# Reordering low parts and statistics in attention, and four weight buffers in routing

### What does this kernel compute?

```python
# attention: 8 query heads, 4 key/value heads of 128, causal, rotary
q, k = q * cos + _rotate_half(q) * sin, k * cos + _rotate_half(k) * sin
attn = softmax(where(causal, -inf, einsum('bhtd,bhsd->bhts', q, k) * scale))
out = einsum('bhts,bhsd->bhtd', attn, v) @ Wo
# feed-forward: a shared expert, and 2 of 8 routed experts for each token
shared = silu(xf @ shared_w1.T) * (xf @ shared_w2.T) @ shared_w3.T
scores = sigmoid(xf @ router_w.T)
_, top_idx = top_k(scores + expert_bias, 2)
gates = scores * one_hot(top_idx, 8).sum(axis=-2)
h1, h2 = split(einsum('td,ehd->teh', xf, w12), 2, axis=-1)
routed = einsum('teh,edh->td', silu(h1) * h2 * gates[:, :, None], w3)
# the whole
x = x + layernorm(attention(layernorm(x)))
x = x + layernorm(shared + routed)
```

### What does the change do?

In attention, pair 1 of every batch but the first makes the third unit's high part (pT_high) before the fourth unit's normalise. On VectorE, the statistics of the next batch's rows (pair 0) move behind the second unit's low part and the fourth unit's inverse; of the second layer norm's statistics (pair 2), tile 2 stays ahead of that low part and tile 3 with the aggregate goes behind it. In the routing phase the weights pass through four buffers in place of two; the two new ones are the arrays of the running sums, which are free once the tiles are named (semaphore `named`). The order of SyncE's loads and stores is changed to suit, and each unit's weight is split on ScalarE behind the unit's gate and high part, where it stood ahead of them.

```diff
@@ attention, ScalarE
                         normalise(b, p, 2)
                         kq_next(1)
                         exponentials(b, p, 3)
+                        pT_high(b, p, 2)
+                        normalise(b, p, 3)
                     else:
                         normalise(b, p, 2)
                         pT_high(b, p, 1)
                         exponentials(b, p, 3)
                         kq_next(1)
-                    normalise(b, p, 3)
+                        normalise(b, p, 3)
                     v_next(0)
                     v_next(1)
                     if p == 2 and last:
                         early_high(0)
-                    pT_high(b, p, 2)
+                    if p != 1 or first:
+                        pT_high(b, p, 2)
@@ attention, VectorE
                     row_max(b, p, 3)
+                    if p == 2 and not first:
+                        x2_statistics(b - 1, (2,))
+                    pT_low(b, p, 1)
+                    if p == 2 and not first:
+                        x2_statistics(b - 1, (3,))
+                    inverse(b, p, 3)
                     if p == 0 and not last:
                         ln_statistics(b + 1, (1, 2, 3))
-                    if p == 2 and not first:
-                        x2_statistics(b - 1, (2, 3))
-                    pT_low(b, p, 1)
-                    inverse(b, p, 3)
@@ shared_ffn, ScalarE
-        def scalar(act, j, q, nth, first_, last, split_at, between=lambda m: None, keep_before=None):
+        def scalar(act, j, q, nth, first_, last, split_at, between=lambda m: None, keep_before=None,
+                   behind=lambda m: None):
             for m in range(units):
                 between(m)
+                work.silu(act, j, m)
+                work.high(act, j, m)
+                behind(m)
                 if m == split_at and not last:
                     work.split_x_high(act, j + 1, 1 - q, nth + q)
-                work.silu(act, j, m)
-                work.high(act, j, m)
@@ split_weights: n % 2 becomes n % count, with count = 4
-            wait_if_any(sp, low, n - 1)
-            sp.dma_start(shape(stage[:, n % 2, :]), src).then_inc(loaded[n % 2], 16)
+            wait_if_any(sp, low, n - count + 1)
+            sp.dma_start(shape(stages[n % count]), src).then_inc(loaded[n % count], 16)
@@ routing_phase
+        named = sem("named")
+        stages = [stage[:, n] for n in range(2)] + [a[:].rearrange("p t e -> p (t e)") for a in sums]
+        load_w, split_high, split_low, w_low = split_weights(sem, expert_w, stages)
@@ routing_phase, SyncE
-                elif j in (SPLIT, SPLIT + 1):
-                    rows = 3 + (j - SPLIT) * 4
-                    if j == SPLIT:
-                        load_rows(rows)
-                    load_w(sp, numbers[done + 2:done + 4])
-                    shared.store(sp, j - 1)
-                    for n in range(1, 4):
-                        load_rows(rows + n - (j - SPLIT))
-                        load_w(sp, numbers[done + 2 + 2 * n:done + 4 + 2 * n])
+                elif j == SPLIT:
+
+                    sp.wait_ge(named, 1)
+                    load_w(sp, numbers[2:5])
+                    load_rows(3)
+                    shared.store(sp, j - 1)
+                    load_w(sp, numbers[5:6])
+                    load_rows(4)
+                    load_w(sp, numbers[6:8])
+                    load_rows(5)
+                    load_w(sp, numbers[8:11])
+                    load_rows(6)
+                elif j == SPLIT + 1:
+                    load_w(sp, numbers[11:12])
+                    shared.store(sp, j - 1)
+                    load_w(sp, numbers[12:14])
+                    load_rows(7)
+                    load_w(sp, numbers[14:15])
+                    load_rows(8)
+                    load_w(sp, numbers[15:16])
+                    load_rows(9)
@@ routing_phase, ScalarE
-                shared.scalar(act, j, q, nth, False, last, 4, lambda m: split_high(act, to_split(j, m)))
+                shared.scalar(act, j, q, nth, False, last, 4, behind=lambda m: split_high(act, to_split(j, m)))
@@ routing_phase, VectorE: the end of name_tiles
-                step(dve.tensor_copy(tile_expert[:], tile_acc[:, (NE - 1) % 2, :]))
+                dve.tensor_copy(tile_expert[:], tile_acc[:, (NE - 1) % 2, :]).then_inc(named, 1)
```

More of the change, by code:

```diff
@@ L1248, in by_twos, with split_weights @@
         slot_work(count - 2 + q, q, count // 2, False, q == 1)
-def split_weights(sem, loads, stage):
-    loaded = [sem("weights_loaded0"), sem("weights_loaded1")]
+def split_weights(sem, loads, stages):
+    count = len(stages)
+    loaded = [sem(f"weights_loaded{n}") for n in range(count)]
     high, low = sem("weights_high"), sem("weights_low")
@@ L1265, in make_high @@
             src, split, shape = loads[n]
-            act.wait_ge(loaded[n % 2], 16 * (n // 2 + 1))
-            act.activation(split(HI), shape(stage[:, n % 2, :]), ACT.Copy).then_inc(high, 1)
+            act.wait_ge(loaded[n % count], 16 * (n // count + 1))
+            act.activation(split(HI), shape(stages[n % count]), ACT.Copy).then_inc(high, 1)
     def make_low(dve, numbers):
@@ L1272, in make_low @@
             dve.wait_ge(high, n + 1)
-            dve.tensor_tensor(split(LO), shape(stage[:, n % 2, :]), split(HI).bitcast(F32),
+            dve.tensor_tensor(split(LO), shape(stages[n % count]), split(HI).bitcast(F32),
                               ALU.subtract).then_inc(low, 1)
@@ L1367, in routing_phase @@
         x_rows = xn2.rearrange("b (i p) c -> b p i c", p=P)
-        load_w, split_high, split_low, w_low = split_weights(sem, expert_w, stage)
+        named = sem("named")
+        stages = [stage[:, n] for n in range(2)] + [a[:].rearrange("p t e -> p (t e)") for a in sums]
+        load_w, split_high, split_low, w_low = split_weights(sem, expert_w, stages)
         units = HID // P
@@ L1409, in work @@
             def work(j, q, nth, first_, last):
-                done = (j - SPLIT) * units
                 if j == PLACE:
```

### What did one profiled run look like?

How to read it: one execution, slowest core, us unless ns; L and a number is a source line. 1 busy time by engine, 2 the same in 40 slices (tenths; PEclk the granted TensorE clock), 3 DMA queues, 4 the chain that set the end, 5 groups by cost and what they waited for, 6 DMA issues and landing times. The chain is left out here.

```text
span 2279.6 us, 46120 instructions
## 1 busy us (share of the span) xinstructions
PE 2193.0 (96%) x13698; PEld 1894.6 (83%) x13699; DVE 1430.2 (63%) x3461; ACT 1439.1 (63%) x3612; POOL 937.5 (41%) x940
## 2 busy tenths in 40 slices
PE   5999999999999999999999989989999999999998
PEld 3888888888888888888888877878888888888887
DVE  5677777777777777777777666653344444456665
ACT  4777777777787787777778764343345555544443
POOL 3444454444454454445444411377400000077764
PEclk9999999999999999999999999999999999999999
DMA  4222323323332332232232331375333333356663
GB/s 127 75 73 72 101 69 83 101 62 81 97 83 66 95 97 74 74 98 72 78 101 64 107 111 48 133 253 185 113 96 105 104 104 105 97 150 171 143 167 79
DMA packets 184369, 234.41 MB, mean 103 GB/s; under 512 B 20337, under 2 KB 141042, under 8 KB 184306
## 3 DMA queue, kind: packets, MB, share of 16 engines
q1 hardware_dynamic: 164098, 192.16, 29.6%
q0 software_dynamic: 20208, 41.44, 7.0%
HBM read 89.87 MB, written 93.32 MB: 80 GB/s over the span
## 5 line engine op out<-in xcount | busy, mean ns | idle before, releaser
L1029 POOL TENSOR_TENSOR kq_all<-shared_result,kq_all 128x512 fp32r<-128x512 f32 x192 | 247.5, 1289 | 405.5 <-ACT kq_all L556 400.5
L1023 POOL TENSOR_TENSOR shared_result<-gate_hidden,wq_in 128x512 f32<-128x512 f32 x192 | 250.2, 1303 | 223.0 <-DMA wq_in<-rope_s 197.4
L385 PE MATMUL bank<-kq_all 128*128 128x512 f32 (+3 forms) x1536 | 326.2, 336 | 12.0 <-POOL kq_all L1029 11.8
L358 PE MATMUL bank<-rows_T,shared_w_split 128*128 128x512 f32 x1152 | 316.1, 410 | 5.8 <-DVE shared_w_split L768 5.8
L563 ACT ACTIVATE probs<-bank,neg_max 128x512 f32<-128x512 f32 (+3 forms) x512 | 267.8, 530 | 72.2 <-DVE neg_max L774 69.7
L768 DVE TENSOR_TENSOR pT<-bank,pT 128x512 fp32r<-128x512 f32 (+3 forms) x512 | 230.5, 481 | 114.4 <-ACT pT L556 113.6
L411 PEld LDWEIGHTS bank<-pT,v_split 128*128 128x128 f32 x1536 | 242.7, 189 | 50.0 <-DVE pT L768 15.9
L572 ACT ACTIVATE probs<-probs,row_inv 128x512 f32<-128x512 f32 (+3 forms) x512 | 265.8, 560 | 13.6 <-DVE row_inv L782 12.9
L411 PE MATMUL bank<-pT,v_split 128*128 128x512 f32 (+3 forms) x1536 | 266.4, 323 | 1.6 <-DVE pT L768 1.2
L556 ACT ACTIVATE pT<-bank 128x512 fp32r<-128x512 f32 (+3 forms) x512 | 201.7, 434 | 105.0 <-PE bank L397 102.1
L385 PEld LDWEIGHTS bank<-kq_all 128*128 128x128 f32 x1536 | 238.7, 192 | 33.8 <-issue 18.1
(11 more groups left out here) (166 smaller groups left out, 4081.0 us busy)
## 6 DMA issues: line engine op xcount, KB each, us to landing
wq_in<-rope_s SPq DMA_DIRECT2D x384, 128.0 KB, 2.3
expert_rows<-filler SPq DMA_DIRECT2D x136, 128.0 KB, 2.0
rows_T<-expert_rows SPq DMA_DIRECT2D x136, 128.0 KB, 2.0
expert_results<-e_y SPq DMA_DIRECT2D x136, 128.0 KB, 1.7
x_in<-_attn_hidden_states_dram SPq DMA_DIRECT2D x16, 512.0 KB, 4.1
x_res<-_attn_hidden_states_dram SPq DMA_DIRECT2D x16, 512.0 KB, 5.5
out_dram<-yn SPq DMA_DIRECT2D x16, 512.0 KB, 3.5
xn<-wkv_in SPq DMA_DIRECT2D x16, 512.0 KB, 3.0
```

Of the source, the lines that this page charges most:

```text
L358: mm = pe.matmul(bank[:], w[:, a, k, head * D:(head + 1) * D], xnT[:, c, k, :], start=(n == 0), stop=(n == 3 * KC - 1))
L385: pe.matmul(bank[:, c0:c0 + keys], kq[:, p % 2, 1 + h, a, i * P:(i + 1) * P], kq[:, p % 2, 0, c, 0:keys], start=(n == 0), stop=False)
L1023: pool.tensor_tensor(roped[:, r, :], rope_c[:, r, :], rope_swapped[:, r, :], ALU.add).then_inc(rope_sum, 1)
L1029: pool.tensor_tensor(kq[:, parity, j, LO, :], roped[:, r, :], kq[:, parity, j, HI, :].bitcast(F32), ALU.subtract).then_inc(kq_lo, 1)
```

### How fast was the old version?

| | us |
|---|---|
| time, median of 3 (2283.93 to 2285.23) | 2284.48 |
| time of the profiled execution | 2281.53 |
| span of the profiled execution | 2279.6 |
| TensorE matmuls busy (PE) | 2193.0 (96%) |
| TensorE weight loads busy (PEld) | 1894.6 (83%) |
| VectorE busy (DVE) | 1430.2 (63%) |
| ScalarE busy (ACT) | 1439.1 (63%) |
| GpSimd busy (POOL) | 937.5 (41%) |

### What was expected?

TensorE, busy for 96% of the span, was taken to set the end, so only its waits could be won: 2284.5 - 16 (attention) - 9 (routing) = 2259.5 us. Predicted 2260 us, range 2252 to 2271 us.

### What happened to the run time?

The edit saved 0.63% of the run time.

The changed kernel took 2268.6 us (median of 4 runs, 2267.4 to 2271.8) and the kernel before 2284.2 us (4 runs, 2282.7 to 2285.2): 15.6 us less, a ratio of 0.9937 with a 95% interval of 0.9925 to 0.9948. The span of the profiled execution fell by 14.4 us, from 2279.6 to 2265.2 us. Two marks in both traces split it. The first is the wait of 0.35 us at the gate and hidden matmuls of the shared expert, where attention is nearly over: it stands at 1351.6 us before and at 1347.0 after. The second is the first matmul of the experts phase: 1651.6 us before and 1637.8 after. So attention gave 4.5 us, the routing phase 9.2 us (300.0 to 290.8 us), and what follows 0.6 us.

The account below looks back on a forecast made before the run.

Parts of the forecast that it names:

- The routing phase, forecast 9 us: Routing phase: with three loads ahead and splits behind gate and high part, 9 of TensorE's 9.8 us of waits go.
- the forecast said of the last loads: Routing phase: the last weight loads still follow row loads, so 9 of TensorE's 9.8 us is taken.
- The forecast's way to a slower end: Routing into experts: scatter delayed by weight loads ends three row blocks late, about 2292 us; chance of slower 0.02.
- Attention, forecast 16 of the 19.8 us: Attention, 150 to 1350 us: of TensorE's 19.8 us in 32 waits, nearly all for transposed units' low parts, 16 won.
- Both waits should go: of 19.8 us I take 16: Attention: the batch's waits of 0.64 and 0.58 us vanish as low parts come sooner; 16 us won in all.
- The inverse behind the statistics comes 0.3 us later in the third pair, with slack behind it: Attention, third pair, VectorE: the inverse is 0.3 us later, with slack behind it.

### Why was the prediction right, and where its sum was off?

**The direction and the range.** The forecast was 2260 us, 2252 to 2271, with TensorE's waits as the thing to win. The measured 2268.6 us lies in the range, near its upper end: 15.6 us were gained where 25 were forecast, 16 in attention and 9 in the routing phase.

**The routing phase, forecast 9 us: right, at 9.2 us, though partly by luck.** This is the larger part of the gain and its main cause: the expert weights no longer stand in SyncE's queue behind row loads that wait for scatters, nor behind busy buffers. SyncE waited 3.5 us for a free weight buffer where it had waited 27.2, ScalarE 12.0 us for weights where it had waited 26.5, and TensorE 2.7 us where it had waited 9.8. With two buffers and the old order of loads put back alone the kernel took 2275.4 us, 6.8 more than the changed one, and the phase was 6.7 us longer. The forecast counted 9 of TensorE's 9.8 us of waits as won; 7.1 us went. Another 1.5 us came from something that it did not name: behind the longest wait of 6.10 us the granted clock had been 0.50 (1.2 GHz), and 24 matmuls had taken 6.0 us where they take 4.5 at 1.00. With the weights' splits put back ahead of the gate alone the phase took 293.4 us; in five kernels with the changed routing code it took 290.2 to 291.8. Of these 1.6 to 3.2 us, 1.2 can be clock elsewhere in the phase, so what that part of the change is worth is not shown. One wait of 2.7 us is left: the last weight stands behind a row load, as the forecast said of the last loads.

**The scatter did not delay the experts.** The forecast's way to a slower end was a scatter of rows held up by weight loads that now stand ahead of them. The experts phase started 13.8 us earlier, and TensorE's wait ahead of it is 4.1 us in both traces.

**Attention, forecast 16 of the 19.8 us: this is the term that was mis-sized; it gave 4.5 us.** The step that failed is "Both waits should go: of 19.8 us I take 16". TensorE waited twice in a batch for the low part of a transposed unit, 0.64 us at the end of pair 1 and 0.58 us at the end of pair 2, and the forecast took 16 of these 19.8 us as time won. Both waits did go, 19.8 us in 32 waits falling to 2.3 us in 2, by the moves that the forecast had followed on the timeline. But a wait that goes is won only up to the next thing that TensorE needs. That was the third rotated head of the next pair, whose high part is last in ScalarE's queue, behind the exponentials of unit 4, and whose low part takes GpSimd 1.29 us. In the kernel before this low part ended 0.13 us before the scores that read it started, so the chain was already as long as TensorE's work with its wait of 0.64 us. After the change TensorE waited 0.46 us at that place, and a batch was shorter only by what the chain had become shorter: the stretch from pair 1 to pair 2 fell by 0.35 us, not 0.64. A batch as a whole fell from 82.08 to 81.77 us, and 14 times 0.31 us are 4.4 us. That this chain held TensorE in pair 1 was shown by taking it away: with the high part made by VectorE instead of ScalarE, and nothing else changed, TensorE's 15 waits of 6.8 us for that low part fell to 3 of 0.6 us, that stretch fell by another 0.59 us, and the kernel took 2263.0 us. Only 0.20 us of that was left in a whole batch, since pair 2 became longer.

By the Trainium skill, page "PSUM — Partial Sum Buffer", section "Engine vs sequencer instructions", ScalarE's, VectorE's and GpSimdE's queues are strict FIFO. The trace agrees: GpSimd's sum was ready at 724.67 us, and the high part waited until 725.03 for the exponentials ahead of it.

**"The inverse behind the statistics comes 0.3 us later in the third pair, with slack behind it" was wrong about the slack.** The lateness was right: in pair 2 the fourth unit's inverse now stands behind the last statistic, and ScalarE waited 0.26 us for it. But ScalarE runs without a gap from that normalise to the third head's high part, and TensorE took over the delay: 0.23 us of wait for the transposed rows, and pair 2 to pair 3 became 0.12 us longer although its wait of 0.58 us had gone. So the statistics' move as a whole won nothing, and the batch's 0.31 us are all from ScalarE's new order in pair 1. With the statistics back in their old place the batch period was the same 81.77 us and the kernel took 2267.2 us; with only the inverse put ahead of the last statistic the period fell to 81.50 us and the kernel took 2264.9 us.

**What stays open.** With the third head's high part on VectorE, pair 2 became 0.39 us longer; the trace puts 0.31 us of it at transposes that wait for a low part whose high part stands in ScalarE's queue, but nothing was taken away there to show it. Whether the two added buffers or the new order of loads won more was not tried apart. Attention's 4.5 us come from the traces. By the times, the kernel with the routing part alone was at 0.9943 (0.9926 to 0.9959) of before, 13.6 us less, and the whole change at 0.9937 (0.9925 to 0.9948), which is too wide to measure attention's part; why the routing part alone won more by the times than the 8.2 us in its trace's routing phase was not found.

### What carries over to other kernels?

Before a wait is counted as a gain, follow the same engine past it to its next input, and read how early that input was ready: if it came within the length of the wait, only that margin is won, and what the change takes off the way to that input. In a loop, compare the period, and the stretches between the same instruction in successive passes, not the sums of waits: here 16.5 us of waits went between 155 and 1300 us, 10.3 us came back, and the period tells the rest. A wait can also cost more than its length, through the clock behind it (here 1.5 us behind a wait of 6.10 us). Loads that wait for nothing should not stand in one queue behind loads that wait for something slow.

### What did the runs show of the hardware that was not expected?

The same wait does not always cost the same. In the first routing block TensorE idles 1.96 us before twelve matmuls of the down product, in all eight traces. In four of them, the kernel before and the changed one among them, these take 1.69 or 1.70 us, at a granted clock of 1.00 (2.4 GHz) in those two. In the other four they take 2.76 to 2.93 us. In the kernel with the weights' splits put back ahead of the gate they took 2.93 us at 0.50 (1.2 GHz), though nothing that stands ahead of them was changed:

```profile
1388.50:1390.50 2.00, 0.04 (x1) 0.00 (x0) 1.30 (x4) 0.63 (x1) 0.00 (x0) 1.00 0.00 0
1390.50:1393.90 3.40, 2.93 (x12) 2.66 (x13) 1.69 (x2) 0.00 (x0) 0.00 (x0) 0.50 0.00 0
```

These are windows of that kernel: length, then busy time of PE, PEld, DVE, ACT and POOL, and the granted clock. So 1.1 to 1.2 us of a difference between two traces can be the clock alone. Ahead of the experts it is the same: behind TensorE's idle time of 4.1 us the first six matmuls took 2.92 us at 0.50 in the kernel before, and 2.01 us at 0.76 in the changed one. Another surprise is small: a copy of 128x512 to the rounded type took 0.43 us on VectorE where ScalarE took 0.63 to 0.70.
